# New slot tables for a cross-attention and feed-forward kernel whose five engines run static schedules

**Profile.** One profiled execution on the slowest core, in us unless ns is written; L12 is line 12 of the kernel. 1 busy time (PEld: TensorE's weight loads), 2 busy tenths in 40 slices (PEclk: granted clock), 3 DMA queues, 4 the chain that ended last, 5 costly groups with the idle time before them and its releaser, 6 DMA issues.

```text
span 369.9 us, 9529 instructions
## 1 busy us (share of the span) xinstructions
PE 342.1 (92%) x3270; PEld 311.6 (84%) x3270; DVE 314.1 (85%) x750; ACT 235.6 (64%) x532; POOL 181.2 (49%) x298
## 2 busy tenths in 40 slices
PE   6557987899999999999999999999999899999985
PEld 5457967698989889888989898998989798978984
DVE  4998279799988899998899989989998989768754
ACT  3562265875878577567576876777776366775452
POOL 3275044164573664655455556265645461554432
PEclk9968599999999999999999999999999999999999
DMA  7997669486634584652734670659163630020001
GB/s 226 338 155 139 123 97 116 75 115 153 123 100 77 130 187 62 75 86 62 138 92 94 150 165 4 127 97 133 19 113 85 133 98 4 4 87 3 31 2 57
DMA packets 61028, 37.67 MB, mean 102 GB/s; under 512 B 33456, under 2 KB 60336, under 8 KB 60976
## 3 DMA queue, kind: packets, MB, share of 16 engines
q1 hardware_dynamic: 60976, 36.99, 50.7%
HBM read 14.04 MB, written 4.19 MB: 49 GB/s over the span
## 4 chain that ended last, share of the span: by engine, by line
PE 62%; DVE 17%; issue 7%; ACT 4%; POOL 4%; DMA 3%; SPq 2%; DVEq 0%; ACTq 0%; POOLq 0%
PE ps_w L833 26%; PE ps_w L826 10%; PE ps_w L863 6%; PE ps_w L855 5%; PE ps_w L818 4%; DVE negmax L730 3%; PE ps_o L883 3%; PE ps_w L845 3%; PE ps_w L883 2%; DVE att L786 2%; DVE hid L796 2%; PE ps_o L935 1%; DMA ks<-k 1%; DVE turned L776 1%; POOL hidT L488 1%
## 5 line engine op out<-in xcount | busy, mean ns | idle before, releaser
L833 PE MATMUL ps_w<-xn2T,wg 128*128 128x256 f32 x384 | 97.5, 292 | 1.9 <-DVE xn2T L646 1.6
L833 PE MATMUL ps_w<-xn2T,wu 128*128 128x256 f32 x384 | 93.0, 279 | 0.0
L488 POOL TENSOR_TENSOR hidT<-hid,hidT 128x256 fp32r<-128x256 f32 x80 | 58.3, 738 | 67.7 <-ACT hidT L565 67.3
L730 DVE TENSOR_REDUCE negmax<-ps_w 128x4 f32<-128x480 f32 x128 | 78.4, 642 | 9.3 <-PE ps_w L855 9.3
L572 ACT ACTIVATE probs<-ps_w 120x512 f32<-120x512 f32 x128 | 70.7, 599 | 11.5 <-PE ps_w L863 11.1
L833 PEld LDWEIGHTS ps_w<-xn2T,wg 128*128 128x128 f32 x384 | 72.1, 188 | 4.5 <-DVE xn2T L646 2.0
L833 PEld LDWEIGHTS ps_w<-xn2T,wu 128*128 128x128 f32 x384 | 72.4, 189 | 0.0
L833 PE MATMUL ps_w<-wd,hidT 128*128 128x256 f32 x384 | 51.7, 285 | 2.4 <-DVE hidT L754 1.4
L796 DVE SCALAR_TENSOR_TENSOR hid<-tanh_g,ps_w 128x256 f32<-128x256 f32 x96 | 38.9, 413 | 16.3 <-ACT tanh_g L578 7.9
L578 ACT ACTIVATE tanh_g<-ps_w 128x256 f32<-128x256 f32 x96 | 35.8, 382 | 25.9 <-PE ps_w L833 22.7
L565 ACT ACTIVATE hidT<-hid 128x256 fp32r<-128x256 f32 x96 | 37.9, 415 | 21.7 <-DVE hid L800 16.6
(11 more groups left out here) (95 smaller groups left out, 596.2 us busy)
## 6 DMA issues: line engine op xcount, KB each, us to landing
qs<-q SPq DMA_DIRECT2D x96, 128.0 KB, 4.3
ks<-k SPq DMA_DIRECT2D x96, 60.0 KB, 3.0
x_tok<-x SPq DMA_DIRECT2D x16, 256.0 KB, 4.1
x_res<-x SPq DMA_DIRECT2D x16, 256.0 KB, 3.8
out<-y SPq DMA_DIRECT2D x16, 256.0 KB, 2.5
ctx_raw<-ctx SPq DMA_DIRECT2D x16, 120.0 KB, 3.6
y<-wgT SPq DMA_DIRECT2D x2, 384.0 KB, 4.2
x<-wuT SPq DMA_DIRECT2D x2, 384.0 KB, 6.0
```

The source lines that it names most:

```text
L488: nc.gpsimd.tensor_tensor(hidT[:, 1, f], hid[:, f % 2], hidT[:, 0, f].bitcast(F32), ALU.subtract).then_inc(hid_lo, 1)
L730: nc.vector.tensor_reduce(negmax[:, n % RING, qt, h0:h0 + AG], bank_of("A", ga, n)[:, 0:AG * NKV].rearrange("p (h k) -> p h k", h=AG), AX. ...
L833: last = nc.tensor.matmul(dst, lhsT, rhs, start=(start and k == 0), stop=(stop and k == len(terms) - 1), skip_group_check=True)
```

**Old kernel.**

- time of three runs, median: 369.49 us (366.59 to 372.55)
- the profiled execution's own time: 371.7 us
- its span in the profile: 369.9 us
- TensorE matmuls busy: 342.1 us (92%)
- VectorE busy: 314.1 us (85%)
- ScalarE busy: 235.6 us (64%)
- GpSimd busy: 181.2 us (49%)
- HBM traffic: 14.04 MB read, 4.19 MB written

**Reference program.**

```python
def _layernorm(x, axis=-1, eps=1e-05):
    m = jnp.mean(x, axis=axis, keepdims=True)
    v = jnp.var(x, axis=axis, keepdims=True)
    return (x - m) / jnp.sqrt(v + eps)
...
    Q = (query @ Wq.T + bq).reshape(B, Nq, H, D).transpose(0, 2, 1, 3)
    K = (key @ Wk.T + bk).reshape(B, Nkv, H, D).transpose(0, 2, 1, 3)
    V = (value @ Wv.T + bv).reshape(B, Nkv, H, D).transpose(0, 2, 1, 3)
    scores = jnp.einsum('bhqd,bhkd->bhqk', Q, K) * SCALE
    scores = scores / temperature
    attn = jax.nn.softmax(scores, axis=-1)
    out = jnp.einsum('bhqk,bhkd->bhqd', attn, V)
    out = out.transpose(0, 2, 1, 3).reshape(B, Nq, C)
    return out @ Wo.T + bo
...
    wg, wu, wd = (w.astype(x.dtype) / 127.0 for w in (w_gate, w_up, w_down))
    h = jax.nn.silu(x @ wg.T) * (x @ wu.T)
    return h @ wd.T
...
    x = x + attention(_layernorm(x), ctx_1024)
    x = x + feed_forward(_layernorm(x))
```

**Modification.** No instruction's shape and no formula changes: only the tables `BANKS`, `START` and `SLOTS` are replaced. On SyncE the context of the first pair, the small tables, wv, wg and wu are issued at earlier steps and wq, wo and the context of the second pair at later ones; the rows of k of the first batch now alternate with those of q. On VectorE the low parts of the integer weights are made at steps 16, 19 and 20 and the split of wo at 24. On TensorE four of the six "squares" steps stand ahead of the first A job at step 24. On GpSimd the third part of q of the first batch comes ahead of a normalisation of a later batch. The steps of all later batches and the banks are new too. The diff, cut (of long tables the first line; the number of steps of each engine is the same):

```diff
--- before.py
+++ after.py
...
-    "q": "4436533266601231",
+    "q": "3400340021142600",
...
 START = {
-    "warm": "0 1 2 3 4 5 6 8 12 13 14 33 38 39 42 43",
-    "squares": "18 29 30 31 34 35",
-    "sum": "45",
-    "read": "75",
-    "int hi": "7 9 13",
+    "warm": "0 1 2 3 4 5 6 7 8 9 13 14 39 40 41 42",
+    "squares": "19 21 22 23 30 37",
+    "sum": "48",
+    "read": "74",
+    "int hi": "4 5 11",
     "v ones": "0",
-    "weight k": "3",
-    "weight q": "5",
-    "ones row": "10 11 12",
-    "weight v": "16",
-    "weight o": "18",
-    "int lo": "22 23 24",
-    "tell": "41",
+    "weight k": "1",
+    "weight q": "4",
+    "ones row": "8 10 11",
+    "weight v": "13",
+    "int lo": "16 19 20",
+    "weight o": "24",
+    "tell": "39",
     "told": "49",
-    "load wk": "1",
-    "load wq": "4",
-    "load small": "6",
-    "load wg": "9 10",
-    "load wu": "12 13",
+    "load wk": "2",
+    "load small": "4",
+    "load wq": "6",
+    "load wv": "7",
+    "load wg": "8 9",
+    "load wu": "10 11",
     "load wd": "15 16",
-    "load wo": "11",
-    "load wv": "14",
+    "load wo": "12",
 }
 
 
 SLOTS = {
-    "normT1": "7 11 23 37 66 106 133 162 185 227 270 293 318 358 393 417",
-    "k": "9 19 64 141 206 252 314 390",
-    "q": "10 17 36 62 85 116 157 180 211 238 277 302 339 367 401 435",
-    "v": "15 16 50 59 94 122 158 179 229 244 273 304 330 365 408 436",
-    "A": "20 21 22 24 25 26 27 28 40 41 48 52 53 56 57 60 65 67 68 72 73 77 78 79 86 87 88 92 93 97 98 108 114 115 117 118 120 124 128 129 143 144 147 148 153 "
...
-    "B": "44 46 47 49 51 54 55 58 70 71 74 76 80 81 82 83 91 95 100 101 102 104 112 113 121 123 130 131 132 137 145 146 151 152 154 155 156 159 160 161 184 186 "
...
-    "max": "26 27 29 31 32 33 34 35 42 43 47 48 50 51 52 53 63 65 66 69 70 71 73 74 77 78 79 85 87 88 89 100 107 108 113 114 119 122 129 130 145 146 147 153 155 "
...
-    "q rest": "13 25 44 61 82 111 164 194 231 269 320 343 388 419 462 506",
-    "stats1": "1 4 8 15 20 36 60 125 135 193 205 257 299 326 404 433",
-    "v out": "19 28 46 62 90 121 161 192 254 280 318 347 383 428 468 502",
-    "exp": "22 23 24 26 27 29 30 31 40 42 43 44 45 46 47 49 54 55 59 60 61 65 75 76 78 81 85 86 87 93 104 105 109 110 111 112 113 116 117 124 143 145 148 149 150 "
...
-    "rsqrt1": "1 3 5 8 9 17 26 31 51 53 69 73 92 98 119 124",
-    "k third": "4 12 19 40 64 86 104 130",
-    "q third": "6 10 11 16 21 32 44 54 63 79 91 99 113 118 132 142",
-    "load x": "0 2 7 8 17 27 39 56 64 79 86 87 99 115 138 140",
-    "load ctx": "3 5 28 57 58 80 102 113",
-    "q rows": "18 19 20 29 30 31 36 37 38 46 47 48 53 54 55 66 67 68 76 77 78 88 89 90 93 97 98 107 108 110 118 119 120 126 129 130 139 141 142 145 147 150 154 157 "
...
-    "k rows": "21 22 23 24 25 26 35 40 41 42 43 45 50 51 52 62 63 65 72 73 74 75 85 92 94 95 100 101 103 104 111 112 116 122 123 124 134 135 137 144 148 149 152 155 "
...
...
+    "normT1": "11 15 20 34 61 109 128 166 182 226 269 297 319 352 393 420",
+    "k": "10 31 65 133 204 261 311 390",
+    "q": "12 18 38 63 85 114 149 184 212 240 276 307 338 365 400 435",
+    "v": "16 17 35 46 96 118 160 168 237 247 277 302 333 369 410 436",
+    "A": "24 25 26 27 28 29 32 33 43 44 49 51 52 56 57 59 66 72 73 75 76 77 78 79 86 87 89 90 93 94 101 107 119 120 122 123 125 126 129 130 145 148 151 153 155 "
...
+    "B": "45 47 50 53 54 55 58 60 67 68 69 70 71 80 81 83 92 95 98 99 103 104 105 112 121 124 131 132 135 137 142 143 146 150 152 154 157 159 161 169 183 187 "
...
+    "max": "29 30 31 32 33 34 35 36 42 44 45 46 47 48 50 51 64 65 66 67 68 69 70 71 77 78 81 82 85 86 91 98 121 122 123 124 125 126 127 128 150 151 152 155 161 "
...
+    "q rest": "12 26 41 59 79 113 156 199 235 268 311 353 387 421 461 501",
+    "stats1": "2 6 14 21 25 53 63 111 138 177 214 257 275 315 383 420",
+    "v out": "17 22 37 58 89 120 160 195 263 273 314 345 388 423 470 508",
+    "exp": "25 26 27 28 29 30 31 32 37 38 41 42 44 45 46 47 55 57 58 59 63 64 67 75 83 84 87 88 90 92 101 103 104 109 111 114 115 116 118 125 143 144 148 149 151 "
...
+    "rsqrt1": "2 3 6 7 9 17 30 35 44 54 68 75 94 102 114 125",
+    "k third": "4 12 22 43 70 86 103 128",
+    "q third": "5 10 11 14 24 32 45 56 66 77 90 98 110 119 130 140",
+    "load x": "0 3 5 14 22 32 33 53 59 72 73 96 100 110 121 142",
+    "load ctx": "1 13 34 48 51 70 85 127",
+    "q rows": "18 19 21 27 28 29 35 36 37 45 46 47 55 56 57 66 68 69 74 75 76 88 89 90 94 97 99 107 111 112 113 114 120 129 130 131 138 139 140 145 147 150 154 155 "
...
+    "k rows": "17 20 23 24 25 26 30 39 40 42 43 44 58 60 61 62 64 65 77 79 80 82 86 91 98 101 102 103 105 106 117 118 119 122 123 124 133 135 136 143 148 149 152 153 "
...
...
```

More of the change, by code:

```diff
@@ L22 @@
 BANKS = {
-    "normT1": "4304230004626216",
-    "q": "4436533266601231",
[L25 to L34, removed]
+    "normT1": "6302406242151602",
+    "q": "3400340021142600",
+    "k": "21532123",
+    "v": "4603204535661145",
+    "A": "41304643650565456423642040023445620632356421503164035210656161505302415403216342321040641234510030245155526542410321643521263042",
+    "shift": "6612043401425002",
+    "B": "16140261323101365063450151422664056431216256153003432452435304423453460113323656026153225031624615540643611416300050534560165245",
+    "pv": "2662316600434225",
+    "wo": "4603612040160060",
+    "normT2": "1062305546621053",
+    "gateup": "516345142513043210424654031460263564635412532503425134503041265156432545326031435134506452434534",
+    "down": "24141325244236632603061331212015",
 }
```

**After the run.** The kernel now needs 1.9% more time.

The changed kernel takes 375.53 us (median of four runs, 374.81 to 376.20), the kernel before 369.43 us: 1.019 times as long, with a 95% interval of 1.013 to 1.025. It is slower; whether by more than 2% is open. The profiled execution took 376.2 us, its span is 374.4 us.

The account below looks back on a forecast made before the run. The prediction took TensorE to bound the kernel from 60 us on, leaving only the start to win: 369.5 - 3.7 (squares) - 0.8 (warm step) = 365.0 us, 80% range 360.0 to 370.5.

Parts of the forecast that it names:

- The later batches stay as they are, since TensorE is full there: From 60 us on: TensorE is busy 39.73 of 40 us (200 to 240 us), so a new order wins almost nothing.
- The strongest way to a slower kernel: Between 60 and 340 us: new banks and slots idle TensorE 5%, 14 us back, 379 us; slower by over 2%: 0.06.
- The first maxima start at most 1 us earlier, nothing counted: At 20 to 30 us: VectorE, busy 9.81 of 10 us with weight splits, lets maxima start at most 1 us earlier.
- Three of five squares steps move into a gap, 3.7 us: Behind the first A job: three of five squares steps, 6.1 us together, move ahead of it, saving 3.7 us.
- The warm steps, 0.8 us gained: Behind the first A job: one of five warm steps, four matmuls, moves ahead of it, saving some 0.8 us.
- The sum as a whole: Whole kernel: 369.5 us less 3.7 for squares and 0.8 for a warm step gives 365.0 us.

**Why the prediction was wrong.**

The prediction was 365.0 us (360.0 to 370.5); the kernel takes 375.53 us, 1.9% (1.3 to 2.5%) more than before (369.43 us). The steps that failed are that the start of the maxima was put at nothing, that three squares steps were to give back 3.7 us, and that all of it was priced at the old order's clock.

**The main cause** is TensorE's clock between 30 and 80 us. In the profiles the changed kernel spends 20.4 us of that stretch at 1.2 instead of 2.4 GHz, the kernel before 10.2 us. Half of the difference is 5.1 us; the spans differ by 4.5 us, the medians by 6.1 us. With 48 idle-filling matmuls added to the changed kernel between 10 and 31 us and two banks moved, the half-clock time between 30 and 50 us fell from 13.6 us to nothing, that between 30 and 80 us to 6.8 us, and the time to 369.67 us, the same as before (ratio 1.000, 0.995 to 1.005). Useless matmuls give back time only by what they do to the clock; the two banks together with warm steps moved but none added gave 373.16 us. The like in the old order brought nothing (372.61 us, ratio 1.005), but there the clock between 30 and 50 us stayed low too (0.71 and 0.77). By the Trainium skill, page "TensorE: Matmul & The Clock Gate", section "HAM oscillation — how this bites in real kernels", a stretch at half clock costs half its length. Where TensorE was the limit this case comes near (slope 0.44 over eleven profiles), and between 10 and 30 us, where VectorE set the pace, no cost shows in them.

The clock is not all of it. A line through 51 runs of the kernel before, time against mean granted clock, gives 374.0 us at the changed kernel's 0.964; it took 375.5 us. So by this estimate some 4.5 of the 6.1 us go with the clock and 1.5 us are left for the order itself.

**The later batches stay as they are, since TensorE is full there**: right. Between 100 and 340 us it was busy for 236.24 us before and 236.52 us after. The strongest way to a slower kernel that the prediction named, 5% of idle time from the new later tables, did not occur.

**The first maxima start at most 1 us earlier, nothing counted**: this step failed. They started 4.9 us later (35.95 instead of 31.05 us). The prediction added up what VectorE has to do and looked only at the rows that the first A job reads. TensorE works in order, and the new order puts the transposes of batch 2 ahead of that job. They waited 3.3 us for a normalisation on GpSimd and started at 30.63 us, when the first A job itself had started in the old order. In that normalisation two tiny instructions took 1.62 and 1.71 us, against 0.20 us undisturbed, while VectorE split the integer weights. By the Trainium skill, page "GPSIMD Engine Reference", section "1. Specifications", GpSimd shares its SBUF interfaces with VectorE and contends with instructions that have two SBUF inputs. The subtraction that splits the weights is such an instruction, and the trace agrees. But this slowing was there before the change (1.71 and 1.72 us); what changed is that TensorE's queue stands behind it. Behind the transposes came three squares steps, and the new banks let the first A job start only when VectorE had emptied q of batch 1, at 33.2 us; the squares, at half clock, ended later still, and the job started at 35.29 us. Putting the normalisation of batch 0 back to the front left the 3.3 us wait, the low clock behind it and the time (375.09 us).

**Three of five squares steps move into a gap, 3.7 us**: this step failed, in place and in size. In the old order the three steps ran from 34.12 to 37.06 us while VectorE was making the last maxima of batch 0, which ended at 36.12 us, and the job behind the squares needs these. So leaving them out there would have let it start at most 0.9 us earlier (an estimate from these three times). The 3.7 us were also largely a price at half clock: 12 matmuls took 2.44 us, at full clock they take 1.50 us. In the changed kernel the gap lay ahead of the transposes, where nothing filled it, and the squares followed it at half clock (12 matmuls in 2.76 us), right ahead of the A job. Another test gave 3.5 us, and its nearness to 3.7 us is luck: in the new order with added warm steps and the k rows of batch 2 sent earlier, putting three squares steps back behind the sixth A job took the kernel from 371.98 to 375.50 us. There they had filled a wait of 2.0 us for the first A job's bank, and the clock was lower without them (17.0 instead of 6.8 us at half clock from 30 to 80 us).

**The warm steps, 0.8 us gained**: they were priced as work, and are there to keep TensorE busy. The change has ten of them at the front instead of seven and two instead of four between 8 and 19 us.

**The sum as a whole** took rates from the kernel before and so took its clock for given. The change moved idle TensorE time between 10 and 31 us, and filling that time kept the changed kernel at full clock between 30 and 50 us. In the old order the same did not hold: with 17.4 of 20 us busy from 10 to 30 us the clock still fell at 34 us.

Left open: whether the late k rows of batch 2 cost anything by themselves. Two thirds of the extra half-clock time in the profile of the changed kernel (6.8 of 10.2 us) lie between 60 and 80 us, behind the wait for these rows. Sending them earlier removed that stretch in the one profile taken, but gave 374.08 us, an interval that overlaps the changed kernel's, and brought nothing on top of the warm steps (371.98 against 369.67 us). What the two moved banks, or another bank for the first A job, do alone was not run. Nor was it isolated which single step of the new order costs the clock; the wait at 27 to 31 us is the likeliest by the trace, but it was only filled together with others. Giving the old start to the new remainder made a jam of its own at 50 to 60 us (376.56 us) and told nothing on the share of the two.

**What to carry to other kernels.**

When steps are put in another order, look for where each in-order engine will idle, not only at what is busy: ahead of every job list what stands before it in its engine's queue and what that waits for, and who holds the job's PSUM bank. Before work is counted as saved, see what its engine would have waited for in that time. Where TensorE is the limit soon after such an idle stretch, price the stretch at half clock too, or fill the idle time with work that was needed anyway, with useless matmuls if there is none. A mean clock doesn't tell the cost: ask which half-clock stretches lie where TensorE sets the pace.

**What the runs showed of the hardware.**

- One kernel with one order differs from run to run by more than most changes are worth, with its clock: in the 51 runs beside the experiments the kernel before took 367.5 to 373.4 us, at mean granted clocks of 0.995 down to 0.965; a line through them has a slope of 0.61 us per us of full-clock time lost, which is 0.31 us per us at half clock.
- In windows of 1 us the granted clock of the changed kernel is at half from about 13.3 to 23.5, 30.3 to 44.0 and 64.5 to 71.3 us, that of the kernel before from 21.5 to 28.3 and 35.2 to 45.4 us. Ahead of the first fall in the changed kernel TensorE had two waits, of 0.33 and 1.96 us, ahead of the second one of 3.33 us.
- A two-operand instruction on 128 x 2 numbers on GpSimd took 0.20 us alone and 1.62 to 1.72 us during VectorE's 128 x 1536 subtractions.
